# A graph layer with residual and layer norm: shorter distances between dense steps, seven slots, larger rings, twelve tiles gathered from indices in memory

### Which function is being tuned?

```python
def reference(x, src, dst, W1, W2, b):       # x: 100000 x 256, 25000 edges, edges sorted by dst
    ones = jnp.ones(src.shape[0])
    out_deg = jnp.maximum(segment_sum(ones, src), 1.0)
    in_cnt = segment_sum(ones, dst)
    t1 = x @ W1
    msg = t1[src] + x[src] * x[dst] @ W2
    msg = msg / (jnp.sqrt(out_deg[src]) * jnp.sqrt(out_deg[dst]))[:, None]
    embed = jnp.where(in_cnt[:, None] > 0, t1 + segment_sum(msg, dst), 0.0)
    embed = leaky_relu(embed + b, 0.01)
    embed = embed / jnp.maximum(norm(embed, axis=1), 1e-12)
    return layernorm(x + embed)              # per row, eps 1e-5
```

### What was edited?

The ring `xy` has 7 slots in place of 8. In a dense step DVE takes the row sums of the step's own chunk (before: of the chunk before it), and ACT normalises and stores the chunk of two steps ago (before: three and four); the reciprocal stands between or behind the row sums. The rings grow by two pairs each, of sources from 18 to 20 and of destinations from 32 to 34. 12 pairs in place of 13 stand among the dense steps, from step 32 on at every fifth (before: from step 20 at every sixth), and two empty dense steps are gone from the list. The destination rows of tiles 1 to 12 are gathered with indices `first_ix` that one DMA brings straight from `dst`, ahead of the wait for the prepared indices. For the padded tile no gather, look-up or scatter is issued; its two look-up columns are set to 1.

```diff
...
     RL = 7
     PL = LEFT // RL
     STEPS = CHUNKS + 1
-    NX = 8
+    NX = 7
     AHEAD = 3
...
-    XP, DP = 18, 32
+    NF = 12
+
+    XP, DP = 20, 34
     KX, KD = 2 * XP, 2 * DP
-    EARLY = 13
-    XLEAD, DLEAD = 26, DP - 2
+    EARLY = 12
+    XLEAD, DLEAD = 28, DP - 2
     NM, NA, NZ, NS, NK = 3, 2, 2, 4, 3
     LAST = 9
 
...
         return range(HT * k, min(HT * (k + 1), USED))
 
 
-    FIRST_PAIR, EVERY = LS + 15, 6
+    FIRST_PAIR, EVERY = LS + 27, 5
     order = []
-    for c in range(STEPS + 4):
+    for c in range(STEPS + 2):
         order.append(("dense", c))
         if c >= FIRST_PAIR and (c - FIRST_PAIR) % EVERY == 0 and (c - FIRST_PAIR) // EVERY < EARLY:
             order.append(("pair", (c - FIRST_PAIR) // EVERY))
...
         lk_p = sb("lk_p", [P, 2, LT])
 
         xy = sb("xy", [P, NX, R, D])
-        bst = sb("bst", [P, 3, R, 6])
+        bst = sb("bst", [P, 2, R, 6])
         mv = sb("mv", [P, NX, R, 2])
         std = sb("std", [P, NX, R])
         rstd = sb("rstd", [P, NX, R])
...
 
         def sources_in(t):
 
-            return s_xsin[t % 8], 16 * (t // 8 + 1)
+            return s_xsin[t % 8], 16 * (min(t, USED - 1 - (USED - 1 - t) % 8) // 8 + 1)
 
         def dests_in(t):
-            return s_xdin[t % 8], 16 * (t // 8 + 1)
+
+            t = 8 if t == 0 else t
+            return s_xdin[t % 8], 16 * (min(t, USED - 1 - (USED - 1 - t) % 8) // 8 + 1)
 
         @block.sync
         def _(sp):
...
                              keys[bass.ds(q * 2 * P, 2 * P)].rearrange("(o e) -> o e", o=1).to_broadcast([P, 2 * P])
                              ).then_inc(s_kr[q % NK], 16)
 
+            with nc.allow_non_contiguous_dma(reason="a few columns of indices"):
+                sp.dma_start(first_ix[:, :], bass.AP(tensor=dst.tensor, offset=TE - 1, ap=[[1, P], [TE, NF]])
+                             ).then_inc(s_first, 16)
             sp.dma_start(bb[:, :], b.rearrange("(o d) -> o d", o=1).to_broadcast([P, D])).then_inc(s_bias, 16)
             sp.wait_ge(s_zero, 1)
             for k, (vec, on) in enumerate(((src, 0), (dst, 0), (dst, 1))):
...
                 for t in (2 * p, 2 * p + 1):
                     if t >= 8:
                         pool.wait_ge(s_xsin[t % 8], 16 * (t // 8))
+                    if t >= USED:
+                        continue
                     nc.gpsimd.indirect_dma_start(
                         xs[:, t % KX, :], None, x, bass.IndirectOffsetOnAxis(ap=rix[:, t, 0:1], axis=0)).then_inc(s_xsin[t % 8], 16)
 
...
                 if p >= DP:
                     pool.wait_ge(s_scat[(p - DP) % 4], 32 * ((p - DP) // 4 + 1))
                 for t in (2 * p, 2 * p + 1):
+                    if 1 <= t <= NF or t >= USED:
+                        continue
                     if t >= 8:
                         pool.wait_ge(s_xdin[t % 8], 16 * (t // 8))
                     nc.gpsimd.indirect_dma_start(
...
             def look_up(g):
                 if g >= NL:
                     pool.wait_ge(s_look[g % NL], 32 * LT * (g // NL))
-                for t in range(LT * g, LT * (g + 1)):
+                for t in range(LT * g, min(LT * (g + 1), USED)):
                     for k in range(2):
                         nc.gpsimd.indirect_dma_start(
                             look[:, t, k:k + 1], None, table,
...
                 if p >= 4:
                     pool.wait_ge(s_scat[p % 4], 32 * (p // 4))
                 for t in (2 * p, 2 * p + 1):
+                    if t >= USED:
+                        continue
                     nc.gpsimd.indirect_dma_start(
                         out, bass.IndirectOffsetOnAxis(ap=six[:, t, 0:1], axis=0), xd[:, t % KD, :], None,
                         bounds_check=last_row, oob_is_err=False).then_inc(s_scat[p % 4], 16)
 
+            pool.wait_ge(s_first, 16)
+            for t in range(1, NF + 1):
+                if t > 8:
+                    pool.wait_ge(s_xdin[t % 8], 16 * (t // 8))
+                nc.gpsimd.indirect_dma_start(
+                    xd[:, t % KD, :], None, x, bass.IndirectOffsetOnAxis(ap=first_ix[:, t - 1:t], axis=0)
+                ).then_inc(s_xdin[t % 8], 16)
             pool.wait_ge(s_rix, 2)
             pool.wait_ge(s_keys, 32)
             pool.wait_ge(s_bias3, 96)
...
             more = XP
             for g in range(LOOKS):
                 look_up(g)
-                if g >= 12 and g % 2 == 0 and more < XLEAD + 2:
+                if g >= 13 and g % 2 == 1 and more < XLEAD + 2:
                     gather_sources(more)
                     more += 1
             assert more == XLEAD + 2
...
                 if p >= 2 and is_pair(p + DLEAD):
                     gather_dests(p + DLEAD)
             for slot in range(4):
-                pool.wait_ge(s_scat[slot], 32 * (-(-(PAIRS - slot) // 4)))
+                pool.wait_ge(s_scat[slot], 32 * (-(-(PAIRS - slot) // 4)) - (16 if slot == (PAIRS - 1) % 4 else 0))
 
         @block.scalar
         def _(act):
...
                 counted = range(PER_STEP * c, min(PER_STEP * (c + 1), BATCHES)) if c >= 0 else range(0)
                 for k in counted[:len(counted) // 2]:
                     highs(k)
-                if is_chunk(c - 3):
-                    dense_norm(c - 3, 0, R // 2)
-                if is_chunk(c - 4):
-                    store(c - 4)
+                if is_chunk(c - 2):
+                    dense_norm(c - 2, 0, R - 3)
+                if is_chunk(c - 1):
+                    dense_std(c - 1)
+                if is_chunk(c - 2):
+                    dense_norm(c - 2, R - 3, R)
+                    store(c - 2)
                 for k in counted[len(counted) // 2:]:
                     highs(k)
-                if is_chunk(c - 2):
-                    dense_std(c - 2)
-                if is_chunk(c - 3):
-                    dense_norm(c - 3, R // 2, R)
 
             def table_root():
                 act.wait_ge(s_clip, 1)
...
                 ins.then_inc(s_setup, 1)
                 dve.wait_ge(s_setup, done[0])
 
+            nc.vector.memset(look[:, USED:TILES, :], 1.0)
             dve.wait_ge(s_bias, 16)
             setup(nc.vector.tensor_copy(split_h[:, 0, :], bb[0:1, :]))
             nc.vector.scalar_tensor_tensor(out=cst[:, :], in0=bb[:, :], scalar=SLOPE, in1=bb[:, :],
...
                                             ALU.add).then_inc(s_added, 1)
                 for k in counted[:len(counted) // 2]:
                     one_hots(k)
-                if is_chunk(c - 3):
-                    slot = (c - 3) % NX
-                    pc, rc = parts(c - 3)
-                    dve.wait_ge(s_recip, c - 2)
+                if is_chunk(c - 1):
+                    slot = (c - 1) % NX
+                    pc, rc = parts(c - 1)
+                    dve.wait_ge(s_bst, c)
+                    for r in range(rc):
+                        last = nc.vector.bn_aggr(mv[0:pc, slot, r, :], bst[0:pc, (c - 1) % 2, r, :])
+                    last.then_inc(s_var, 1)
+                row_sums(c, 0, R - 3)
+                if not counted:
+                    recip(c - 1)
+                row_sums(c, R - 3, R)
+                for k in counted[len(counted) // 2:]:
+                    one_hots(k)
+                if counted:
+                    recip(c - 1)
+                if is_chunk(c - 1):
+                    slot = (c - 1) % NX
+                    pc, rc = parts(c - 1)
+                    dve.wait_ge(s_recip, c)
                     nc.vector.scalar_tensor_tensor(
                         out=nmr[0:pc, slot, 0:rc], in0=mv[0:pc, slot, 0:rc, 0], scalar=-1.0,
                         in1=rstd[0:pc, slot, 0:rc], op0=ALU.mult, op1=ALU.mult).then_inc(s_rstd, 1)
-                if is_chunk(c - 2):
-                    slot = (c - 2) % NX
-                    pc, rc = parts(c - 2)
-                    dve.wait_ge(s_bst, c - 1)
-                    for r in range(rc):
-                        last = nc.vector.bn_aggr(mv[0:pc, slot, r, :], bst[0:pc, (c - 2) % 3, r, :])
-                    last.then_inc(s_var, 1)
-                if is_chunk(c - 1):
-                    slot = (c - 1) % NX
-                    pc, rc = parts(c - 1)
-                    dve.wait_ge(s_added, c)
-                    for r in range(rc):
-                        last = nc.vector.bn_stats(bst[0:pc, (c - 1) % 3, r, :], xy[0:pc, slot, r, :])
-                    last.then_inc(s_bst, 1)
-                for k in counted[len(counted) // 2:]:
-                    one_hots(k)
-                if is_chunk(c - 2):
-                    slot = (c - 2) % NX
-                    pc, rc = parts(c - 2)
-                    dve.wait_ge(s_std, c - 1)
+
+            def row_sums(c, first, last):
+                if is_chunk(c):
+                    slot = c % NX
+                    pc, rc = parts(c)
+                    if first == 0:
+                        dve.wait_ge(s_added, c + 1)
+                    for r in range(first, min(last, rc)):
```

(15 more changed lines are left out.)

### Where does the old version spend its time?

One profiled execution on the slowest core, in us unless ns is written; L12 is line 12 of the kernel. 1 busy time (PEld: TensorE's weight loads), 2 busy tenths in 40 slices (PEclk: granted clock), 3 DMA queues, 4 the chain that ended last, 5 costly groups with the idle time before them and its releaser, 6 DMA issues.

```text
span 1306.3 us, 16670 instructions
## 1 busy us (share of the span) xinstructions
PE 759.2 (58%) x3665; PEld 512.1 (39%) x3665; DVE 1040.0 (80%) x3682; ACT 877.3 (67%) x2231; POOL 956.9 (73%) x1003
## 2 busy tenths in 40 slices
PE   2973002112222123322219999999999999999940
PEld 1431001001111012211107777677777777777730
DVE  5978899999999999999976666666666666666650
ACT  3997677877877777777785555555555555555650
POOL 2777777777777777777747777777777777777775
PEclk9997555556655566666659999999999999999975
DMA  6437999999999999999963434344343444444321
GB/s 253 142 105 268 411 387 378 358 395 361 365 363 375 377 355 348 342 352 352 350 250 82 108 108 114 112 115 119 117 120 117 119 121 119 120 118 120 103 94 63
DMA packets 85708, 293.19 MB, mean 224 GB/s; under 512 B 27393, under 2 KB 42090, under 8 KB 60776
## 3 DMA queue, kind: packets, MB, share of 16 engines
q1 hardware_dynamic: 30056, 116.45, 26.0%
q10 hardware_dynamic: 14368, 102.81, 18.9%
q0 software_dynamic: 41184, 72.86, 18.6%
HBM read 168.44 MB, written 128.85 MB: 228 GB/s over the span
## 4 chain that ended last, share of the span: by engine, by line
DVE 40%; PE 33%; ACT 8%; POOL 8%; DMA 7%; issue 3%; SPq 1%; ACTq 0%; POOLq 0%; DVEq 0%
PE ps L860 18%; DVE bst L674 17%; DVE xy L651 15%; ACT oh_hi L465 5%; PE ps L832 5%; PE ps L821 5%; DMA out_dram<-xd,six 4%; DVE mv L667 4%; POOL out_dram L394 3%; POOL xs L368 2%; PE ps L845 2%; ACT xy L438 2%; POOL xd L377 2%; PE ps L854 2%; DMA xy<-in_x_dram 1%
## 5 line engine op out<-in xcount | busy, mean ns | idle before, releaser
L438 ACT ACTIVATE xy<-xy,nmr,rstd 128x256 f32<-128x256 f32 (+1 forms) x783 | 404.3, 587 | 122.0 <-DVE nmr L659 122.0
L385 POOL DMA_INDIRECT look<-degree_root_table,tix x396 | 373.9, 944 | 120.7 <-issue 120.7
L860 PE MATMUL ps<-w_sb,ab 128*128 128x256 f32 x1584 | 389.8, 402 | 0.0
L821 PE MATMUL ps<-xs,match 128*1 128x256 f32 x394 | 124.3, 398 | 456.2 <-ACT xs L496 358.9
L860 PEld LDWEIGHTS ps<-w_sb,ab 128*128 128x128 f32 x1584 | 308.6, 200 | 66.2 <-issue 24.8
L674 DVE BATCH_NORM_STATS2 bst<-xy 128x6 f32<-128x256 f32 (+1 forms) x783 | 261.8, 403 | 0.0
L368 POOL DMA_INDIRECT xs<-in_x_dram,rix x198 | 193.4, 977 | 82.3 <-issue 57.9
L394 POOL DMA_INDIRECT out_dram<-xd,six x198 | 199.0, 1005 | 72.7 <-issue 51.9
L377 POOL DMA_INDIRECT xd<-in_x_dram,rix x198 | 188.3, 951 | 61.9 <-issue 59.1
L651 DVE TENSOR_TENSOR xy<-xy,ps 128x2048 f32<-128x2048 f32 x98 | 219.2, 2237 | 5.3 <-DMA xy<-in_x_dram 5.3
L821 PEld LDWEIGHTS ps<-xs,match 128*1 128x1 f32 x394 | 17.3, 81 | 508.2 <-issue 507.7
(11 more groups left out here) (79 smaller groups left out, 891.7 us busy)
## 6 DMA issues: line engine op xcount, KB each, us to landing
xy<-in_x_dram SPq DMA_DIRECT2D x97, 1024.0 KB, 8.9
out_dram<-xy ACTq DMA_DIRECT2D x97, 1024.0 KB, 8.6
kr<-edge_keys SPq DMA_DIRECT2D x99, 128.0 KB
look<-degree_root_table,tix POOLq DMA_INDIRECT x396, 6.1
xs<-in_x_dram,rix POOLq DMA_INDIRECT x198, 2.9
xd<-in_x_dram,rix POOLq DMA_INDIRECT x198, 2.9
out_dram<-xd,six POOLq DMA_INDIRECT x198, 2.4
xy<-in_x_dram SPq DMA_DIRECT2D x1, 672.0 KB, 5.7
```

The source lines that it names most:

```text
L385: nc.gpsimd.indirect_dma_start(look[:, t, k:k + 1], None, table, bass.IndirectOffsetOnAxis(ap=tix[:, t, k:k + 1], axis=0)).then_inc(s_look ...
L438: ins = nc.scalar.activation(xy[0:pc, slot, r, :], xy[0:pc, slot, r, :], ACT.Identity, scale=rstd[0:pc, slot, r:r + 1], bias=nmr[0:pc, slo ...
L821: nc.tensor.matmul(ps_c, match[:, t // 2 % NM, t % 2, 0:1], xs[:, t % KX, :], start=True, stop=True).then_inc(s_csum, 1)
L860: last = nc.tensor.matmul(acc, ab[:, q % NA, m, h, k, :], w_sb[:, m, k, :], start=False, stop=(h == 1 and m == 1 and k == KB - 1))
```

### What were the times without the change?

| what | value |
|---|---|
| time, median of 3 (lowest to highest) | 1307.78 us (1306.91 to 1309.16) |
| the profiled execution's own time | 1308.06 us |
| its span | 1306.3 us |
| DVE busy | 1040.0 us (80%) |
| POOL busy | 956.9 us (73%) |
| ACT busy | 877.3 us (67%) |
| PE busy | 759.2 us (58%) |
| memory read and written | 168.44 MB and 128.85 MB |

### What happened to the run time?

The edit saved 1.0% of the run time.

| what | before | after |
|---|---|---|
| time, median | 1307.35 us (4 runs) | 1294.14 us (1293.74 to 1295.09, 4 runs) |
| ratio to before | | 0.9898, 95% interval 0.9885 to 0.9911 |
| the profiled execution's own time, its span | 1308.06, 1306.3 us | 1294.23, 1292.4 us |
| first scatter begins | 685.77 us | 686.50 us |
| last scatter ends on POOL | 1295.26 us | 1282.13 us |

The change is faster by 13.2 us. The last three rows already say where: the list of transfers behind the dense stage is 13.9 us shorter, and it begins 0.7 us later.

The account below looks back on a forecast made before the run. The prediction took GpSimd's list of indirect transfers behind the dense stage to set the end. Its terms, 14 + 4 + 5 - 3 - 4, made about 16 us less: 1290 us expected, between 1274 and 1307, faster with 0.83.

Parts of the forecast that it names:

- the main term: GpSimd's indirect transfers behind the last dense store: 463 in place of 474, at 1.285 us each, 14 us less.
- The pair fewer among the dense steps: Dense stage, VectorE: a pair costs it 4.1 us, so one pair fewer gives these back.
- The shorter end of the dense stage: Behind VectorE's last add: ScalarE has about two chunks left to normalise in place of three, some 5 us less.
- the price of the beginning: Start of the kernel: fetching 1536 single indices first delays it by perhaps 3 us.
- the term for ScalarE's hold on VectorE: Dense steps with pairs: ScalarE, held by an edge pair, holds VectorE's reciprocal 0 to 2 us each, 4 for twelve.
- its path: TensorE's edges at the end: its last pair scattered and closed by about 1285 us, which caps larger gains.
- The strongest way to a slower end: Dense steps with a pair wait for ScalarE or a load, 3 us or more each; 40 us would give 1317 us.

### Why was the prediction right, and where its sum was off?

The direction and the main term were right: the change gained 13.2 us, because GpSimd's list of transfers behind the dense stage became 13.9 us shorter, while it began 0.7 us later.

The list was forecast to fall from 474 to 463 indirect transfers at 1.285 us, 14 us less. From the first scatter to the end of the last it fell from 609.5 to 595.6 us. That this is the cause, and not something that goes with it, was shown by a run: with the rings of 18 and 32 pairs and the padded tile's transfers put back, and everything else of the change kept, the kernel took 1308.7 us, the time of before within 0.2%. The cost lies in issuing. GpSimd is busy 0.95 to 1.00 us with a transfer and 0.3 us pass before the next, while a scatter lands 2.4 us after its issue. The Trainium skill, Perfetto Trace Analysis, section "DMA Instruction — SWDGE (GPSIMD)", says that such an instruction's interval in the profile is the generating of descriptors and not the movement of data; the trace agrees, since transfers land after their instruction has ended and the next one starts meanwhile.

The pair fewer among the dense steps was forecast at 4.1 us for VectorE; a pair measured 4.13. The shorter end of the dense stage was forecast at some 5 us; from the beginning of VectorE's last add to the end of ScalarE's last normalising it went from 18.0 to 13.2 us. Both were right.

The step that failed is the price of the beginning, "perhaps 3 us" for fetching single indices first. The start did come 3.9 us later, but the forecast left out that a distance of two steps moves ScalarE's normalising forward into the histogram, where ScalarE is the busy engine, since it makes the one-hot rows that are counted. The histogram took 9.1 us more; ahead of its last one-hot row ScalarE normalised 24 rows in place of 12, which is 6.2 us of it, and with the one-hot rows put first, which leaves 16, it ended 4.9 us sooner. The forecast also left out the gain that goes with a late start: the kernel before waited 5.3 us for a load at the eleventh chunk, and the new one didn't. Of 13.0 us lag behind the histogram 8.1 were left at the eleventh chunk. The pair fewer took off 4.1 and a wait of VectorE for ScalarE put 1.5 on, which comes to about the 5.4 found at the last add; the shorter end of the stage took back 4.8, and 0.6 to 0.7 us stayed. The forecast had the dense stage 2 us shorter. That it missed by less than 3 us is partly luck: the beginning cost 10 us more than forecast, but 4.9 of these were given back where the old wait for a load fell away, which the forecast did not know of, and 2.5 by the term for ScalarE's hold on VectorE, which was set too high (below).

The start's delay was also taken to reach the end in full, and the runs contradict that. With the one-hot rows put ahead of the normalising on ScalarE, VectorE waited 3.9 us for loads behind the earlier end of the histogram, and the time fell to 1293.0 us, by 1.2. Without the early fetch of indices and the early gathers the first dense add came 4.5 us sooner, VectorE waited 1.9 us for loads, and the time fell to 1292.8 us, by 1.4. Early in the dense stage of the changed kernel the DMA engines are full, as a window of its trace shows (150 to 170 us, DMA share and GB/s last):

```profile
150.00:170.00 20.00, 0.00 (x0) 0.00 (x0) 20.00 (x70) 16.01 (x34) 15.10 (x17) 0.50 1.02 419
```

That this fullness is what makes the loads late was not isolated. The Trainium skill, HBM Reference, section "Specifications (TRN2)", has a core that streams alone at about 425 GB/s, bounded by its DMA engines; the 419 GB/s here agree with that.

ScalarE, held by an edge pair, was expected to hold VectorE's reciprocal for 0 to 2 us a pair, 4 us over twelve. Among the steps with pairs there was one such wait, behind the first pair:

```profile
289.71 0.20 DVE L717 RECIPROCAL rstd<-std 128x8 f32<-128x8 f32 x1 [1.94 <-ACT std L470]
```

Its size lies inside the range for one pair, but the other eleven pairs cost nothing of the kind. The kernel before had 0.4 us there, so the term measured 1.5 us and not 4. The two other waits of this kind stand outside the pairs (0.5 us behind the histogram, 2.3 us behind the last chunk, where before it was 3.2).

TensorE was forecast to end where it did, starting earlier with one pair more, and its path to cap the time at about 1285 us. It started its work behind the dense stage no earlier and ended at 1264.6 us in place of 1256.7. So its path is already felt at the measured 1294 us: nine scatters before the end GpSimd waited until 1270.57 us for finished rows, 0.46 us longer than usual, and issued the nine back to back from there. A list made shorter still would gain next to nothing here, as an estimate from these rows, unless the rows are ready sooner too; no run tried it.

The strongest way to a slower end, a dense stage held by loads with one slot less, was a real danger, and the shorter distances avert it. With the old dense steps, 7 slots and the shorter list the kernel took 1318.6 us: twenty waits for loads, and a first scatter 19.8 us later than before. The new steps make no gain of their own, as the run with the old list showed; they free the slot that holds the larger rings.

### What carries over to other kernels?

When an engine issues a list of transfers back to back until the end, count the list: every transfer that moves ahead of the point where it starts, or falls away, is worth its issue time, here 1.29 us, until the next path holds the list up. Look for that point along the whole end of the list and not only at its last item: here the last rows were ready 4.5 us early, and yet a scatter eight places before the last had already waited for its own. Larger rings move transfers forward, and memory for them may come from another ring if its holders let go sooner; judge the two changes together, since neither need show a gain alone. A step's distance also decides in which stage its work falls, so look at which engine is full there, and remember that time won ahead of a stage that waits for loads can be mostly handed back, as here 3.7 us of 4.9 and 3.1 of 4.5.

### What did the runs show of the hardware that was not expected?

With 7 slots and the old distances the times scattered over 12 us (1312.97 to 1324.58), while each of the other kernels here stayed within 3.1 us. Its dense stage is the only one that waited for loads twenty times, and that this makes its time less steady is a guess from four executions, of which one was profiled; what was longer in the others is not known.
